# Weighted sum of expert rows merged with the neighbour products, expert bias added at the experts' output

**Trace summary.** One profiled execution on the slowest core, in us unless ns is written; L12 is line 12 of the kernel. 1 busy time (PEld: TensorE's weight loads), 2 busy tenths in 40 slices (PEclk: granted clock), 3 DMA queues, 4 the chain that ended last, 5 costly groups with the idle time before them and its releaser, 6 DMA issues. The chain is left out here.

```text
span 2957.5 us, 44680 instructions
## 1 busy us (share of the span) xinstructions
PE 2307.8 (78%) x13784; PEld 1884.6 (64%) x13784; DVE 1781.4 (60%) x3022; ACT 1092.5 (37%) x2361; POOL 984.0 (33%) x1096
## 2 busy tenths in 40 slices
PE   3069788566654984899999975889989879597885
PEld 2068767544443872789999852668879658386771
DVE  7955455599996654566666646246622258444775
ACT  0022211377773321556666621211122312233660
POOL 1277777366665001221222113000000017403654
PEclk9999899899996997899999985989979989799995
DMA  3031234300003313132315123011020011202545
GB/s 121 0 118 62 79 124 149 133 7 7 7 7 144 116 58 128 58 128 67 139 46 185 68 62 121 32 43 49 28 82 22 15 44 36 90 18 75 189 149 185
DMA packets 101355, 236.08 MB, mean 80 GB/s; under 512 B 35440, under 2 KB 40304, under 8 KB 98688
## 3 DMA queue, kind: packets, MB, share of 16 engines
q1 hardware_dynamic: 65856, 150.07, 14.3%
q0 software_dynamic: 35392, 84.59, 9.3%
HBM read 233.66 MB, written 79.56 MB: 106 GB/s over the span
## 5 line engine op out<-in xcount | busy, mean ns | idle before, releaser
L2872 POOL DMA_INDIRECT rec_dram<-rec,rec_place x256 | 272.8, 1065 | 86.6 <-issue 80.0
L690 PE MATMUL graph_psA<-graph_cols,graph_row 128*128 128x512 f16 x384 | 121.6, 400 | 150.6 <-DVE graph_row L663 116.0
L1781 PE MATMUL expertsA__psH<-expertsA__xh,expertsA__w1h 128*128 128x256 f32 x736 | 208.4, 283 | 9.5 <-DVE expertsA__w1l L1726 7.1
L1781 PE MATMUL expertsA__psH<-expertsA__xh,expertsA__w1l 128*128 128x256 f32 x736 | 207.4, 282 | 0.0
L1781 PE MATMUL expertsA__psH<-expertsA__xl,expertsA__w1h 128*128 128x256 f32 x736 | 207.3, 282 | 0.0
L660 DVE TENSOR_SCALAR graph_cols<-graph_number,graph_rec 128x512 f16<-128x512 f16 x384 | 175.9, 476 | 0.0
L599 POOL TENSOR_TENSOR graph_bias<-graph_hot,graph_rec 128x256 f32<-128x256 f16 x192 | 129.1, 673 | 90.1 <-DVE graph_hot L656 52.2
L1633 POOL DMA_INDIRECT expertsA__w<-in_A_W,A_wnew x44 | 45.0, 1023 | 326.8 <-DVE expertsA__w2l L1732 195.0
L1793 PE MATMUL expertsA__psY<-expertsA__w2h,expertsA__hh 128*128 128x512 f32 x368 | 147.9, 402 | 5.9 <-issue 5.9
L1781 PEld LDWEIGHTS expertsA__psH<-expertsA__xh,expertsA__w1h 128*128 128x128 f32 x736 | 140.4, 191 | 11.1 <-issue 7.3
L1793 PE MATMUL expertsA__psY<-expertsA__w2l,expertsA__hh 128*128 128x512 f32 x368 | 145.9, 397 | 0.0
(11 more groups left out here) (641 smaller groups left out, 7326.0 us busy)
## 6 DMA issues: line engine op xcount, KB each, us to landing
ys_dram<-expertsA__y SPq DMA_DIRECT2D x23, 512.0 KB, 2.8
ys_dram<-expertsB__y SPq DMA_DIRECT2D x23, 512.0 KB, 2.9
nmean_adj<-adj_dram SPq DMA_DIRECT2D x16, 512.0 KB, 3.6
av_dram<-aproj_av SPq DMA_DIRECT2D x8, 528.0 KB, 3.0
attn_v<-av_dram SPq DMA_DIRECT2D x8, 528.0 KB, 11.4
X<-in_x SPq DMA_DIRECT2D x1, 4096.0 KB, 18.5
rec_dram<-rec,rec_place POOLq DMA_INDIRECT x256
xh_dram<-lin_xh SPq DMA_DIRECT2D x8, 512.0 KB, 2.6
```

The costliest lines, as they stand in the source:

```text
L690: pe.matmul(psA[n][:, :], row16[:, n, i], cols[:, n, i], start=(i == 0), stop=(i == 1))
L1781: mm = pe.matmul(psH[(u * FC + f) % RING][:, 0:BLK], a[:, c, n], b[:, c], start=(c + k == 0), stop=(c == DC - 1 and k == 2))
L2872: pool.indirect_dma_start(out=G.rec_dram, out_offset=bass.IndirectOffsetOnAxis(ap=G.rec_place[:, j:j + 1], axis=0), in_=G.rec[:, j], in_of ...
```

**Old kernel.**

| what | value |
|---|---|
| median of 3 runs | 2957.68 us (2957.44 to 2962.6) |
| the profiled execution: its own time, and its span | 2959.38 us, 2957.5 us |
| TensorE busy in the span; mean granted clock | 78%; 0.917 |
| last store of the experts' output issued | 1748.43 us |
| first and last gather of expert rows in `combine` start | 1754.62 and 1806.09 us, 32 gathers of 967 ns, 3.5 us to landing |
| `combine`, 1754 to 1811 us: TensorE, VectorE busy; clock | 38.91, 44.88 of 57 us; 0.50 |
| `neighbour_products`, 1850 to 1940 us: TensorE, VectorE busy; clock | 76.77, 25.17 of 90 us; 0.93 |
| a multiply-add of gathered rows into X; statistics of a tile | 752 ns; 694 ns |
| statistics of a normalised tile; normalising a tile | 685 ns; 541 ns |
| rest of a block's transpose; rest of a product tile | 1224 ns; 692 ns |
| the experts' output copied out of PSUM, one tile | 690 ns |
| gather of expert weights: issue to landing, least / median / most | 8.4 / 10.2 / 12.0 us |

**Reference program.**

```python
def _L0_ffn_ref(x, Wr, br, W1, b1, W2, b2):
    ...
    top2_prob, top2_idx = jax.lax.top_k(probs, 2)
    comb = jnp.zeros((n, e), x.dtype).at[jnp.arange(n)[:, None], top2_idx].add(top2_prob)
    h = jax.nn.gelu(jnp.einsum('nd,edh->enh', xf, W1) + b1[:, None, :], approximate=False)
    o = jnp.einsum('enh,ehd->end', h, W2) + b2[:, None, :]
    y = jnp.einsum('ne,end->nd', comb, o)
...
def _L1_gnn_ref(x, w, edge_index):
    ...
    neighbor_mean = summed / jnp.maximum(deg, 1.0)[:, None]
    message = jnp.concatenate([x, neighbor_mean], axis=-1)
    weighted = jnp.einsum('of,nf->no', w, message)
    return jax.nn.relu(weighted)
...
x = x + _L0_ffn_ref(_layernorm(x, axis=-1)[None], ...)[0]
xn = _layernorm(x, axis=-1)
x = x + _L1_gnn_ref(xn, L1_gnn_w, edge_index) + _L1_mix_ref(xn[None], ...)[0]
```

**Patch.**

`combine` is kept for the last layer alone. In the first layer, the gathered rows' weighted sum moves into a new phase `combine_products`, which does for each block of two tiles the weighted sum, the statistics, the layer norm, the transposes and the products, written out for all 8 blocks with the next blocks' sum and norm ahead of the current block's rests. The bias `b2` is no longer multiplied by the gates on TensorE: `experts` gathers the owning expert's row of `b2` for each group (256 KB) and adds it where the output is moved out of PSUM. The gates' table is no longer built in the first layer's routing, which writes the owner of each group instead.

```diff
-            sl = Step(dve, S.slotted, 0, 8)
+            sl = Step(dve, S.slotted, 0, 9)
...
+                sl.do(dve.tensor_copy(G.owner[:, :], bg.bucket[:, :]))
...
             count()
-            gates()
             if shared:
+                gates()
                 shared_sum(1)
                 shared_rest(2)
...
-def experts(nc, G, w, pre, E):
+def experts(nc, G, w, pre, E, biased):
...
+        if biased:
+            b2 = ph.sb("b2", [P, 2, D])
...
                 if g >= 2:
                     load_w2(g - 1)
+                if biased:
+                    if g >= 2:
+                        pool.wait_ge(S.y_ready, done(g - 2, 2) + BASE)
+                    gather(b2[:, u], w[pre + "b2"], G.owner[:, g:g + 1], b2_in[u])
...
                 dve.wait_ge(stored[u], (g - u) * 8 + BASE)
+                if biased:
+                    dve.wait_ge(b2_in[u], (g - u) * 8 + 16)
                 for j in range(2):
                     dve.wait_ge(S.y_done, g * 2 + j + 1 + 2 * LEAD + BASE)
-                    dve.tensor_copy(y[:, u, j], psY[j][:, :]).then_inc(S.y_ready, 1)
+                    if biased:
+                        dve.tensor_tensor(y[:, u, j], psY[j][:, :], b2[:, u], ALU.add).then_inc(S.y_ready, 1)
+                    else:
+                        dve.tensor_copy(y[:, u, j], psY[j][:, :]).then_inc(S.y_ready, 1)
 
...
-                if out is None:
-                    dve.wait_ge(S.x_ready, x_done(t) + BASE)
-                    tile_stats(dve, G, t).then_inc(S.stats, 1)
...
+def combine_products(nc, G, w):
+    RING = 4
+    with Phase(nc, "nprod") as ph:
...
+        @block.gpsimd
+        def _(pool):
+            def rows(t):
+                if t >= RING:
+                    pool.wait_ge(S.x_ready, t - RING + 1 + BASE)
+                for k in range(TOPK):
+                    pool.indirect_dma_start(
+                        out=y[:, t % RING, k], out_offset=None, in_=G.ys_dram,
+                        in_offset=bass.IndirectOffsetOnAxis(ap=G.place[:, k * NT + t:k * NT + t + 1], axis=0)
+                        ).then_inc(y_in[t % RING], 16)
+            def power(b):
+                pool.wait_ge(S.var_ready, b + 1 + BASE)
+                pool.tensor_tensor(rstd[:, b % 2], var[:, b % 2], G.minus_half[:, 0:2], ALU.pow
+                                   ).then_inc(S.rstd_ready, 1)
+            rows(0)
+            rows(1)
+            for b in range(NB):
+                if b + 1 < NB:
+                    rows(2 * b + 2)
+                    rows(2 * b + 3)
+                power(b)
+        @block.vector
+        def _(dve):
+            def combine(b):
+                for t in (2 * b, 2 * b + 1):
+                    dve.wait_ge(y_in[t % RING], 32 * (t // RING + 1))
+                    dve.scalar_tensor_tensor(out=G.X[:, t], in0=y[:, t % RING, 0], scalar=G.gate[:, t, 0:1],
+                                             in1=G.X[:, t], op0=ALU.mult, op1=ALU.add).then_inc(S.x_first, 1)
+                for t in (2 * b, 2 * b + 1):
+                    dve.wait_ge(S.x_first, t + 1 + BASE)
+                    dve.scalar_tensor_tensor(out=G.X[:, t], in0=y[:, t % RING, 1], scalar=G.gate[:, t, 1:2],
+                                             in1=G.X[:, t], op0=ALU.mult, op1=ALU.add).then_inc(S.x_ready, 1)
+                for t in (2 * b, 2 * b + 1):
+                    dve.wait_ge(S.x_ready, t + 1 + BASE)
+                    tile_stats(dve, G, t).then_inc(S.x_stats, 1)
...
+            def normalise(b):
+                u = b % 2
+                dve.wait_ge(S.rstd_ready, b + 1 + BASE)
+                dve.scalar_tensor_tensor(out=shift[:, u], in0=mean[:, u], scalar=-1.0, in1=rstd[:, u],
+                                         op0=ALU.mult, op1=ALU.mult).then_inc(S.shift_ready, 1)
+                dve.wait_ge(S.shift_ready, b + 1 + BASE)
+                if b >= 2:
+                    dve.wait_ge(S.t_done, b - 1 + BASE)
+                    dve.wait_ge(kept[u], 16 * (b // 2) + BASE)
+                for j in range(2):
+                    dve.tensor_scalar(xn[:, u, j], G.X[:, 2 * b + j], rstd[:, u, j:j + 1], shift[:, u, j:j + 1],
+                                      ALU.mult, ALU.add).then_inc(S.xn_ready, 1)
...
+            combine(0)
+            variance(0)
+            rest_w(0)
+            normalise(0)
+            combine(1)
+            variance(1)
+            rest_x(0)
+            rest_w(1)
+            second_stats(0)
+            for b in range(NB):
+                if b + 1 < NB:
+                    normalise(b + 1)
+                if b + 2 < NB:
+                    combine(b + 2)
+                rest_y(2 * b)
+                if b + 1 < NB:
+                    rest_x(b + 1)
+                if b + 2 < NB:
+                    variance(b + 2)
+                if b + 1 < NB:
+                    second_stats(b + 1)
+                rest_y(2 * b + 1)
...
+            split_w(0)
+            split_w(1)
+            split_x(0)
+            act.wait_ge(S.w_lo, 2 + BASE)
+            for b in range(NB):
+                products(2 * b)
+                if b + 1 < NB:
+                    split_x(b + 1)
+                products(2 * b + 1)
...
+            transposes(0)
+            for b in range(NB):
+                pe.wait_ge(S.x_lo, b + 1 + BASE)
+                products(2 * b)
+                if b + 1 < NB:
+                    transposes(b + 1)
+                products(2 * b + 1)
...
-                experts(nc, G, w, "A_", E)
-            combine(nc, G, w, "A_", None)
-        with nc.sbuf_tensor("Y1", [P, NT, D], F32) as G.Y1, nc.sbuf_tensor("Y2h", [P, NT, D], F32R) as G.Y2h, \
-                nc.sbuf_tensor("Y2l", [P, NT, D], F32R) as G.Y2l:
-            neighbour_products(nc, G, w)
-            neighbour_mean(nc, G)
+                experts(nc, G, w, "A_", E, True)
+            with nc.sbuf_tensor("Y1", [P, NT, D], F32) as G.Y1, nc.sbuf_tensor("Y2h", [P, NT, D], F32R) as G.Y2h, \
+                    nc.sbuf_tensor("Y2l", [P, NT, D], F32R) as G.Y2l:
+                combine_products(nc, G, w)
+                neighbour_mean(nc, G)
```

More of the change, by code:

```diff
@@ L1620, in experts @@
         psY = [ph.ps(f"psY{i}", [P, D]) for i in range(2)]
-        names = ("sw_b_in0 sw_b_in1 sw_w1_in sw_w2_in sw_xs_in0 sw_xs_in1 "
+        names = ("sw_b_in0 sw_b_in1 sw_b2_in0 sw_b2_in1 sw_w1_in sw_w2_in sw_xs_in0 sw_xs_in1 "
                  "w1_hi w1_lo w2_hi w2_lo t_done x_hi x_lo "
@@ L1625, in experts @@
         b_in, xs_in, stored = (S.sw_b_in0, S.sw_b_in1), (S.sw_xs_in0, S.sw_xs_in1), (S.stored0, S.stored1)
+        b2_in = (S.sw_b2_in0, S.sw_b2_in1)
         block = ph.block()
@@ L1806, in _, with combine @@
             loop(pe, NST, body, peel=2)
-def combine(nc, G, w, pre, out):
+def combine(nc, G, w, out):
     RING = 4
-    with Phase(nc, f"combine{pre}") as ph:
+    with Phase(nc, "combineB_") as ph:
         b2 = ph.sb("b2", [EXPERTS, D])
@@ L1822, in combine @@
                  "t_done combT_ready b_done x_biased "
-                 "x_first x_ready out0 out1 stats").split()
+                 "x_first x_ready out0 out1").split()
         S = type("Sems", (), dict(zip(names, ph.sems(*names))))
@@ L1833, in _, with body @@
         def _(sp):
[L1834 to L1844, removed]
+            sp.dma_start(b2[:, :], w["B_b2"]).then_inc(S.w_in, 16)
+            rows = out.rearrange("(t p) d -> p t d", p=P)
+            def body(t, u):
+                sp.wait_ge(S.x_ready, x_done(t) + BASE)
+                sp.dma_start(rows[:, bass.ds(t, 1), :].rearrange("p a d -> p (a d)"),
+                             token_tile(G.X, t)).then_inc(stored[u], 16)
+            loop(sp, NT, body)
+            for u in range(2):
+                sp.wait_ge(stored[u], 16 * NT // 2 + BASE)
         @block.gpsimd
@@ L1909, in _ @@
             loop(pe, NT, body)
[L1912 to L2028, removed]
-                    n = slice(j * P, (j + 1) * P)
-                    for k, (free, sem) in enumerate(((S.y1_ready, S.y1_done), (S.y2_lo, S.y2_done))):
-                        if isinstance(b, int) and b + j == 0:
-                            pe.wait_ge(S.w_lo, k + 1 + BASE)
-                        pe.wait_ge(free, b * 2 + BASE)
-                        for c in range(DC):
-                            for i, (x, wt) in enumerate(((xh, wh), (xh, wl), (xl, wh))):
-                                mm = pe.matmul(psY[k][j][:, :], x[:, u, c, n], wt[:, k, c],
-                                               start=(c + i == 0), stop=(c == DC - 1 and i == 2))
-                        mm.then_inc(sem, 1)
-            transposes(0, 0)
-            loop(pe, NB, body, peel=1, head=2)
@@ L3075, in routing_tables, with _, variance, second_stats @@
     G.tok = sb("tok", [P, 2 * NST], I32)
+    G.owner = sb("owner", [P, NST], I32)
     G.gate = sb("gate", [P, NT, TOPK])
     G.comb = sb("comb", [P, NT, EXPERTS])
+def combine_products(nc, G, w):
+    RING = 4
+    with Phase(nc, "nprod") as ph:
```

(108 more changed lines are left out.)

**After the run.** Run time went down by 2.6%.

The kernel takes 2882.7 us (median of 4 runs, 2880.61 to 2884.09) against 2958.5 us before: a ratio of 0.9741, 95% interval 0.9724 to 0.9758, or 75.8 us less.

The account below looks back on a forecast made before the run. It took two stages in series, the weighted sum paced by VectorE and the products by TensorE. Terms of 53 + 17 - 2 + 1 = 69 us less led to 2888 us, range 2876 to 2904.

Parts of the forecast that it names:

- The products start 53 us earlier: First layer's products: starting after the first block's sum alone takes some 25 us in place of 77.9, 53 us less.
- The weighted sum was said to be paced by VectorE: First layer's sum stage before: VectorE sets its pace, with GpSimd's gathers beside it and TensorE nearly idle.
- The turns between blocks give 17 us: Products' stage: transposes between two products shrink each turn from 3.7 to 1.3 us, 7 turns, 17 us less.
- TensorE stays the pace, VectorE just under it: Merged phase: VectorE's work for a block sums to 10 to 11 us, just under TensorE's 12.5.
- The new bias gather holds GpSimd's queue and costs 2 us: Experts: bias gather delays the next first-weight gather from 1351.3 to about 1360.5 us; at most 7 weight changes, 2 us in all.
- the way to a slower kernel, 4 us in each of 22 groups: Experts: the held queue costs TensorE 88 us against the 70 gained, ending at 2976 us; slower given 0.03.
- Dropping the gates' table gives under 1 us: First layer's routing: no longer building the gates' table gives back under 1 us, entered as 1 in the sum.

**Why the prediction was right, and where it was wrong.**

The forecast was 2888 us, 70 us less, in a range of 2876 to 2904; measured were 2882.7 us, 75.8 us less. The gain has two main causes of nearly equal size. First, the products no longer wait for the whole weighted sum: with the sum of all blocks put back ahead of the products the kernel took 2912.8 us, 30.1 us more. Second, the transposes of the next block stand between two product tiles and TensorE no longer idles at each turn: this alone, in the kernel before, gave 2932.4 us, 25.8 us less. The rest, 17 to 20 us, is a sum that does less and a phase boundary that is gone.

- **The products start 53 us earlier.** Right in size: the first product came 77.9 us after the stage's first instruction before and 24.6 us after it now. The forecast counted four gathers, four multiply-adds, norm, transposes and splits to 25 us. But it gave all 53 us to starting after one block. With the sum ahead of the products the first product came at 1809 instead of 1778 us, against 1831.5 before, so of the 53 us 31 to 34 are overlap (34 when counted from the stage's first gather) and the others come from a leaner sum, fewer steps before the first product and the missing barrier. The forecast gave no price to these.
- **The weighted sum was said to be paced by VectorE.** Wrong. Taking the bias off VectorE, 0.68 us a tile, moved the kernel by 1.3 us (ratio 0.9994, interval 0.9984 to 1.0004), and VectorE then waited 24.5 us for gathered rows in place of 2.2. GpSimd set the pace of 3.36 us a tile, with a copy of places, its wait, and two gathers. It did no harm to the sum of the forecast, since the merged phase drops both.
- **The turns between blocks give 17 us.** Mis-sized, and misread: the products' stage shrank by 23.2 us, from 120.1 to 96.9 (first product to the last rest's start). The forecast took one block of 14.8 us as the type and seven turns of 3.7 us. There are six turns behind the first block, of 3.7 to 5.4 us, 4.7 in the mean, and they fell to 0.9 (11.88 us less two tiles of 5.5), not to 1.3. One turn too many and each too short are errors of opposite sign, so that 17 came as near as it did is in part luck. Nor is a turn norm, transposes, split and rest one after another, as the forecast had it. TensorE waits until ScalarE has copied the last product (1908.72), VectorE has taken its rest (1909.49) and then normalised the next block (1910.10). It transposes, and goes on with products at 1912.07, ahead of the split at 1912.35:

```profile
1908.72 0.60 ACT L2006 ACTIVATE Y2h<-nprod_psY 128x512 f32 x1 [2.15 <-PE nprod_psY L2036]
...
1910.10 0.99 DVE L1959 TENSOR_SCALAR nprod_xn<-X,nprod_ln_rstd,nprod_ln_shift 128x512 f32 x2
...
1911.22 1.09 PE L2021 MATMUL nprod_psT<-ident,nprod_xn 128*128 128x128 f32 x8 [2.62 <-DVE nprod_xn L1959]
...
1912.07 0.47 PE L2036 MATMUL nprod_psY<-nprod_wh,nprod_xh 128*128 128x512 f32 x1
...
1912.35 1.03 ACT L1996 ACTIVATE nprod_xh<-nprod_psT 128x1024 fp32r<-128x1024 f32 x1 [3.03 <-PE nprod_psT L2021]
```

- **The price of a long turn**, which the forecast left out. Four of the six are long: after 2.5 to 2.8 us without work TensorE restarts at full clock, falls to a granted clock of 0.50 some 0.7 to 1.4 us later, the lower of its two levels (1.2 GHz), and runs seven or eight matmuls at that rate, 0.43 us apart in place of 0.23. Ten matmuls with an unused result, put into each turn of the kernel before, kept the clock at 1.00 and took 7.1 us off, though they add work. The stage's mean clock of 0.93 had hinted at this before the change. The Trainium skill, TensorE: Matmul & The Clock Gate, in "HAM oscillation — how this bites in real kernels", tells of a matmul kernel whose waits for DMA between bursts of matmuls make every burst start cold. The trace agrees in part: it happened in four turns of six, and the clock fell after the restart, not ahead of it.
- **TensorE stays the pace, VectorE just under it.** Right: TensorE was busy for 96.2 of the 98 us of the products' stage, VectorE for 65.5, and the blocks run evenly at 11.88 us, with VectorE busy for 9.3 us of each where 10 to 11 were forecast. The same even blocks, 12.0 us, show in the kernel before with the turn alone, where VectorE has no sum to do.
- **The new bias gather holds GpSimd's queue and costs 2 us.** The mechanism was right, the cost nothing. The first-weight gather went out 9.5 us later, at 1360.8 instead of 1351.3, and ScalarE waited for weights in 7 groups, at most 2.6 us where 3 were forecast. The forecast counted 4 us in hand for TensorE, and that was enough: TensorE did not wait for these weights once more than before. From first output to last the experts took 514.1 us in place of 514.3. So the way to a slower kernel, 4 us in each of 22 groups, did not open.
- **Dropping the gates' table gives under 1 us.** Not contradicted, but too small to be shown: the experts' first output came 1.1 us earlier, while in the profiles of five kernels with this shorter routing it lies anywhere from 1229.4 to 1233.9 us.

**What to carry to other kernels.**

When a stage bound by one engine follows a stage bound by another, merging them block by block is worth the shorter stage minus its first block, here 30 to 34 us. It cost nothing here (11.88 us a block with the sum in it, 12.07 without), where each queue has the next block's work ahead of the wait for the current one; no run tried another order. Size a gap on TensorE from all its occurrences and with the granted clock beside it: a gap of 2.6 us cost up to 1.7 us more after it ended. Before taking work off an engine, see which engine has no idle time in that loop; here only GpSimd's share counted, and relieving VectorE alone bought waiting.

**What was not expected of the hardware.**

After gaps of 2.5 to 2.8 us on TensorE the granted clock dropped in four turns of six, and not in the other two, with the same instructions in each. The length of the gap does not sort them: 2.51, 2.55, 2.62 and 2.73 us with a drop, 2.62 and 2.75 without. GpSimd's power took 2.70 us the first time in the merged phase and 0.69 to 0.72 us in the seven that followed, on the same size; the one batched power over all 16 tiles had taken 2.93 us before:

```profile
L3007 POOL TENSOR_TENSOR nprod_ln_rstd<-nprod_ln_var,minus_half x8: 693/717/2697, 1768.0 to 1849.0; 128x2 f32<-128x2 f32 x8
```

The columns are the least, median and most time in ns, then the first and last start. When the copies between GpSimd's gathers were dropped in the kernel before, a gather took 1100 ns in place of 978, which kept a third to a half of the expected gain. That the gathers are packed is not enough to explain it: packed just as closely in the merged kernel with its sum ahead of the products, they took 1010 ns. In the slower case 14 of the 32 took 1.04 to 1.42 us, and each of these began inside a multiply-add of VectorE, while the other 18 took 0.95 to 0.96 us and began outside one. That points at VectorE; the cause itself stays open.
